# Row maxima of two heads side by side in the halves of TensorE's array, from stacks stored ready made

### Which function is being tuned?

```python
HEADS = 16                       # Dh = 8, B, T, C = 8, 512, 128
q = split_heads(_binlinear(x, Wq, bq))
k = split_heads(_binlinear(x, Wk, bk))
v = split_heads(_binlinear(x, Wv, bv))
att = jnp.einsum('bhtd,bhsd->bhts', q, k) * scale
att = jax.nn.softmax(att, axis=-1)
y = jnp.einsum('bhts,bhsd->bhtd', att, v)
```

### What does the change do?

The mx pass uses the first 64 of the 72 rows. A fill is now one block of 128 queries for two heads, head u of the pair in rows 64u to 64u+63 of the array, in place of two blocks of queries for one head. For this the third and fourth head of each group of four have their stack in rows 64 to 127 and 0 to 7, with the two rows for the maximum in rows 8 and 9; rows 10 to 63 hold zeros, and their st matmul goes over 128 rows. The stacks are written to DRAM with their repetition, in nine stores of 128 KB each for q and for k, and loaded in three transfers per group and tensor. The maximum's rows take four transfers per group in place of two. The ones and zeros come by DMA from two small tiles that GpSimd sets, in place of memsets of 32 rows of the k stacks. The store of k moves from the end of a batch's transfers to behind the first spread_max of the next.

```diff
@@ -27,7 +27,8 @@
 MROW = PROD
 M_PARTS = 2
 STACK = PROD + M_PARTS
-ONES0 = 64
+COPIES = PARTS * PARTS
+HALF = 64
 SCALE = float(DH) ** -0.5
 EPS = 1e-5
 U32 = mybir.dt.uint32
@@ -94,6 +95,8 @@
+        no_rows = sb("no_rows", [P, 2 * T], BF16)
+        one_rows = sb("one_rows", [P, 2 * T], BF16)
...
-        q_dram = [nc.dram_tensor(f"q_parts{i}", (PARTS, DH, H, T), BF16).ap() for i in range(2)]
+        q_dram = [nc.dram_tensor(f"q_rows{i}", (PROD, H, T), BF16).ap() for i in range(2)]
-        k_dram = [nc.dram_tensor(f"k_parts{i}", (H, DH, PARTS, T), BF16).ap() for i in range(2)]
+        k_dram = [nc.dram_tensor(f"k_rows{i}", (PROD, H, T), BF16).ap() for i in range(2)]
...
-        ROW_DMAS = 16 * M_PARTS
+        ROW_DMAS = 16 * 2 * M_PARTS
...
@@ -343,7 +347,7 @@
         def fill_of(f):
 
             b, g = f // (2 * HG * G), f // (2 * HG) % G
-            return Batch(b), g, f // 2 % HG, f % 2
+            return Batch(b), g, f // TT % 2, f % TT
 
         def fills_at(b, n):
@@ -359,7 +363,7 @@
 
         def all_stored(b, i):
 
-            return (16 * PARTS, 16)[i] * (b.n + 2)
+            return 16 * COPIES * (b.n + 2)
 
         def first_part(dve, b, i, done):
@@ -384,11 +388,21 @@
 
             return vs[i][:].rearrange("p t (y r s) e -> p (t y) r s e", y=YG, r=2)[:, :, r, :, V_STEP * r:V_STEP * (r + 1)]
 
-        two_ones = 1.0 + 0x3F80 * 2.0 ** -23
-
-        def fill_keys(eng, i):
-
-            eng.memset(ks[i][ONES0:ONES0 + 32].rearrange("p h t -> p (h t)").bitcast(F32), two_ones).then_inc(key_ones[i], 1)
+        def store_copies(eng, b, i, h0, h1):
+
+            dram, stored = ((q_dram, q_stored), (k_dram, k_stored))[i]
+            for r in range(COPIES):
+                part = (r % PARTS, r // PARTS)[i]
+                eng.dma_start(dram[b.par][DH * r:DH * (r + 1), h0:h1, :].rearrange("d h t -> h d t"),
+                              qk_parts[i][DH * h0:DH * h1, part, :]).then_inc(stored, 16)
+
+        def load_rows(eng, b, i, g):
+
+            dram, dst = ((q_dram, qs), (k_dram, ks))[i]
+            low, up = slice(HG * g, HG * g + 2), slice(HG * g + 2, HG * g + 4)
+            eng.dma_start(dst[b.par][0:PROD, low, :], dram[b.par][:, low, :]).then_inc(stack_loaded[b.par][g], 16)
+            eng.dma_start(dst[b.par][HALF:P, up, :], dram[b.par][0:HALF, up, :]).then_inc(stack_loaded[b.par][g], 16)
+            eng.dma_start(dst[b.par][0:PROD - HALF, up, :], dram[b.par][HALF:PROD, up, :]).then_inc(stack_loaded[b.par][g], 16)
 
         def fill_values(eng, i):
@@ -429,40 +443,31 @@
                     for g in range(G):
                         hold(sp, stack_loaded[b.par][g], STACK_DMAS * b.half)
                 sp.wait_ge(parts_ready, 2 * b.n + i + 1)
-                if i == 0:
-                    for j in range(PARTS):
-                        sp.dma_start(q_dram[b.par][j].rearrange("d h t -> h d t"), qk_parts[0][:, j, :]).then_inc(q_stored, 16)
-                else:
-                    sp.dma_start(k_dram[b.par].rearrange("h d i t -> (h d) i t"), qk_parts[1][:]).then_inc(k_stored, 16)
-
-            def store_q_heads(h0, h1):
-
-                for j in range(PARTS):
-                    sp.dma_start(q_dram[0][j][:, h0:h1, :].rearrange("d h t -> h d t"), qk_parts[0][DH * h0:DH * h1, j, :]
-                                 ).then_inc(q_stored, 16)
-
-            def load_q_stack(b, g):
+                store_copies(sp, b, i, 0, H)
+
+            def load_fixed(i):
+
+                for t in (qs[i], ks[i]):
+                    upper = t[:].rearrange("p (g s) t -> p g (s t)", s=HG)[:, :, 2 * T:]
+                    sp.dma_start(upper[MROW + HALF - P:HALF], no_rows[MROW + HALF - P:HALF, :].unsqueeze(1).to_broadcast(
+                        [P - MROW, G, 2 * T])).then_inc(fixed_loaded[i], 16)
+
+            def load_ones(i):
+
+                sp.wait_ge(fixed_loaded[i], 32)
+                for u in range(2):
+                    row = (MROW + HALF * u) % P
+                    half = ks[i][:].rearrange("p (g s) t -> p g (s t)", s=HG)[:, :, 2 * T * u:2 * T * (u + 1)]
+                    sp.dma_start(half[row:row + M_PARTS], one_rows[row:row + M_PARTS, :].unsqueeze(1).to_broadcast(
+                        [M_PARTS, G, 2 * T])).then_inc(fixed_loaded[i], 16)
+
+            def load_stack(b, g):
 
                 if b.const >= 2:
                     hold(sp, pv_done, SLOTS * (b.n - 1))
-                elif g == 0:
-                    sp.wait_ge(key_ones[b.par], 1)
-                if b.const > 0 or g > 0:
-                    sp.wait_ge(q_stored, all_stored(b, 0))
-                for i in range(PARTS):
-                    sp.dma_start(qs[b.par][i:PROD:PARTS, HG * g:HG * (g + 1), :],
-                                 q_dram[b.par].rearrange("j d h t -> (j d) h t")[:, HG * g:HG * (g + 1), :]
-                                 ).then_inc(stack_loaded[b.par][g], 16)
-
-            def load_stack(b, g):
-
-                load_q_stack(b, g)
-                sp.wait_ge(k_stored, all_stored(b, 1))
-                for j in range(PARTS):
-                    r = j * PARTS * DH
-                    sp.dma_start(ks[b.par][r:r + PARTS * DH, HG * g:HG * (g + 1), :],
-                                 k_dram[b.par].rearrange("h d i t -> (d i) h t")[:, HG * g:HG * (g + 1), :]
-                                 ).then_inc(stack_loaded[b.par][g], 16)
+                for i in range(2):
+                    sp.wait_ge((q_stored, k_stored)[i], all_stored(b, i))
+                    load_rows(sp, b, i, g)
 
             def store_modulation():
@@ -484,9 +489,11 @@
             def spread_max(b, g, done):
 
                 sp.wait_ge(misc_free, done + 1)
-                for k in range(M_PARTS):
-                    sp.dma_start(qs[b.par][MROW + k:MROW + k + 1, HG * g:HG * (g + 1), :].rearrange("p h (t q) -> p (h t) q", t=TT),
-                                 m_rows[g % 2][:, k, :]).then_inc(m_row_loaded[g % 2], 16)
+                for u in range(2):
+                    for k in range(M_PARTS):
+                        row, h0 = (MROW + HALF * u) % P + k, HG * g + 2 * u
+                        sp.dma_start(qs[b.par][row:row + 1, h0:h0 + 2, :].rearrange("p h (t q) -> p (h t) q", t=TT),
+                                     m_rows[g % 2][2 * TT * u:2 * TT * (u + 1), k, :]).then_inc(m_row_loaded[g % 2], 16)
 
             def load_x_again(b):
@@ -494,22 +501,27 @@
                     sp.wait_ge(stats2_ready, TT * b.n)
                 sp.dma_start(x_ep[:], x[bass.ds(b.n, 1)].rearrange("o (t p) c -> p (o t) c", p=P)).then_inc(x_ep_loaded, 16)
 
+            sp.wait_ge(rows_set, 2)
+            load_fixed(0)
             load_x(B1)
+            load_ones(0)
             sp.wait_ge(parts_ready, 1)
-            store_q_heads(0, HG)
-            sp.wait_ge(q_stored, 16 * PARTS)
-            load_q_stack(B0, 0)
-            store_q_heads(HG, H)
+            store_copies(sp, B0, 0, 0, HG)
+            sp.wait_ge(q_stored, 16 * COPIES)
+            load_rows(sp, B0, 0, 0)
+            store_copies(sp, B0, 0, HG, H)
             for g in range(1, G):
                 load_stack(B0, g)
+            load_fixed(1)
             load_x(B1.plus(1))
+            load_ones(1)
             spread_max(B0, 0, use(AHEAD, "m0"))
-            for i in range(2):
-                store_parts(B1, i)
+            store_parts(B1, 0)
 
             def body(b, first, last):
                 spread_max(b, 1, use(b, "m1"))
                 if not last:
+                    store_parts(b.plus(1), 1)
                     load_stack(b.plus(1), 0)
                 load_x_again(b)
                 spread_max(b, 2, use(b, "m2"))
@@ -533,8 +545,6 @@
                 if not last:
                     spread_max(b.plus(1), 0, use(b, "m0"))
                     load_stack(b.plus(1), 3)
-                if b.const < B - 2:
-                    store_parts(b.plus(2), 1)
 
             batches(body)
...
+            pool.memset(no_rows[:], 0.0).then_inc(rows_set, 1)
+            pool.memset(one_rows[:], 1.0).then_inc(rows_set, 1)
...
-            fill_keys(pool, 1)
-            pool.wait_ge(key_ones[1], 1)
...
@@ -780,15 +790,11 @@
             evacuate_v(B0, use(AHEAD, "v_0"))
 
             act.wait_ge(parts_ready, 2)
-            act.dma_start(k_dram[0][0:HG].rearrange("h d i t -> (h d) i t"), qk_parts[1][0:HG * DH]).then_inc(k_stored, 16)
+            store_copies(act, B0, 1, 0, HG)
             project_in(B1, use(AHEAD, "ln1_1"))
-            act.wait_ge(key_ones[0], 1)
-            act.wait_ge(k_stored, 16)
-            for j in range(PARTS):
-                r = j * PARTS * DH
-                act.dma_start(ks[0][r:r + PARTS * DH, 0:HG, :], k_dram[0].rearrange("h d i t -> (d i) h t")[:, 0:HG, :]
-                              ).then_inc(stack_loaded[0][0], 16)
-            act.dma_start(k_dram[0][HG:H].rearrange("h d i t -> (h d) i t"), qk_parts[1][HG * DH:P]).then_inc(k_stored, 16)
+            act.wait_ge(k_stored, 16 * COPIES)
```

(32 more changed lines are left out.)

### Where does the old version spend its time?

One profiled execution on the slowest core, in us unless ns is written; L12 is line 12 of the kernel. 1 busy time (PEld: TensorE's weight loads), 2 busy tenths in 40 slices (PEclk: granted clock), 3 DMA queues, 4 the chain that ended last, 5 costly groups with the idle time before them and its releaser, 6 DMA issues.

```text
span 756.0 us, 13020 instructions
## 1 busy us (share of the span) xinstructions
PE 638.7 (84%) x3650; PEld 300.0 (40%) x3651; DVE 520.4 (69%) x1176; ACT 408.6 (54%) x845; POOL 269.6 (36%) x316
## 2 busy tenths in 40 slices
PE   4679999998997999899899899989998977788820
PEld 1322223333333333233233233222465977777720
DVE  6469888896886788688588778863467644444417
ACT  2225777865775676476467567658541444434410
POOL 7030041414406144241422503213433445555445
PEclk9959999999999899799799989989999999999975
DMA  3432232222232232122212212103202222222239
GB/s 87 112 91 67 54 102 67 81 60 82 61 96 81 61 92 76 52 72 70 81 47 80 84 46 56 50 27 127 73 1 73 68 64 64 66 64 63 65 99 246
DMA packets 65332, 56.81 MB, mean 75 GB/s; under 512 B 10069, under 2 KB 59639, under 8 KB 65280
## 3 DMA queue, kind: packets, MB, share of 16 engines
q1 hardware_dynamic: 60268, 46.63, 22.4%
q0 software_dynamic: 4352, 8.47, 3.3%
q10 hardware_dynamic: 660, 1.09, 0.5%
HBM read 38.43 MB, written 17.98 MB: 75 GB/s over the span
## 4 chain that ended last, share of the span: by engine, by line
PE 64%; DVE 17%; issue 7%; ACT 6%; DMA 3%; SPq 2%; POOL 0%; another core or an unknown queue 0%; DVEq 0%; ACTq 0%; POOLq 0%
PE pv L1370 13%; PE st L1359 13%; PE mx L1344 12%; PE st L1529 11%; DVE neg_max L942 9%; ACT pt L755 4%; PE misc L1246 3%; PE mx L1466 2%; PE pv L1538 2%; PE misc L1538 2%; PE misc L1276 2%; PE misc L1282 1%; PE st L1476 1%; DVE ln L906 1%; DVE vs L1190 1%
## 5 line engine op out<-in xcount | busy, mean ns | idle before, releaser
L755 ACT ACTIVATE pt<-st 128x512 f32<-128x512 f32 x496 | 282.3, 598 | 164.1 <-PE st L1359 138.7
L942 DVE TENSOR_REDUCE neg_max<-mx 128x2 f32<-128x1024 f32 x256 | 305.3, 1216 | 92.4 <-PE mx L1344 79.1
L1359 PE MATMUL st<-qs,ks 74*128 74x512 bf16 x496 | 177.8, 399 | 28.8 <-issue 15.7
L1344 PE MATMUL mx<-ks,qs 72*128 72x512 bf16 x512 | 164.7, 405 | 14.9 <-DVE neg_max L942 11.3
L1370 PE MATMUL pv<-pt,vs 128*32 128x512 f32 x1024 | 142.5, 630 | 0.4 <-ACT pt L755 0.4
L1359 PEld LDWEIGHTS st<-qs,ks 74*128 74x128 bf16 x496 | 40.8, 100 | 175.0 <-ACT pt L755 104.4
L697 POOL DMA_INDIRECT results<-qs,home_u x72 | 71.6, 994 | 80.9 <-ACT qs L869 64.8
L1529 PE MATMUL st<-vs 128*128 128x128 f32 x576 | 78.3, 279 | 20.9 <-DVE vs L1190 17.4
L658 POOL DMA_INDIRECT routed<-rec,row_u x64 | 63.5, 992 | 66.0 <-DVE row_u L1023 48.1
L1344 PEld LDWEIGHTS mx<-ks,qs 72*128 72x128 bf16 x512 | 48.9, 102 | 82.1 <-DVE neg_max L942 28.4
L1529 PEld LDWEIGHTS st<-vs 128*128 128x128 f32 x576 | 69.9, 192 | 25.4 <-ACT vs L856 17.0
(11 more groups left out here) (175 smaller groups left out, 686.0 us busy)
## 6 DMA issues: line engine op xcount, KB each, us to landing
qs<-q_parts SPq DMA_DIRECT2D x96, 96.0 KB
ks<-k_parts SPq DMA_DIRECT2D x93, 96.0 KB
ks<-routed SPq DMA_DIRECT2D x72, 65.0 KB
q_parts<-qk_parts SPq DMA_DIRECT2D x21, 128.0 KB
k_parts<-qk_parts SPq DMA_DIRECT2D x7, 384.0 KB
x_in<-L_attn_x SPq DMA_DIRECT2D x8, 256.0 KB, 3.5
x_ep<-L_attn_x SPq DMA_DIRECT2D x8, 256.0 KB, 3.3
qs<-results SPq DMA_DIRECT2D x8, 256.0 KB, 4.8
```

The costliest lines, as they stand in the source:

```text
L755: act.activation(pt[n % 2][:, hh, :], score_bank(b, n, hh), ACT.Exp, scale=SCALE).then_inc(exp_done, 1)
L942: dve.tensor_reduce(neg_max[g % 2][:, hh, 2 * half:2 * half + 2], mx_bank[half][:], AX_X, ALU.max, negate=True).then_inc(mx_free, 1)
L1344: last = pe.matmul(mx_bank[half][:, t, :], qs[b.par][0:PROD, h, q0:q0 + P], ks[b.par][0:PROD, h, :], start=True, stop=True)
L1359: pe.matmul(score_bank(b, n, hh), ks[b.par][0:STACK, h, j * P:(j + 1) * P], qs[b.par][0:STACK, h, :], start=True, stop=True).then_inc(st_f ...
```

### What were the times without the change?

| | |
|---|---|
| median of three runs | 762.39 us |
| the profiled execution's own time | 757.75 us |
| its span | 756.0 us |
| PE busy | 638.7 us (84%) |
| DVE busy | 520.4 us (69%) |
| ACT busy | 408.6 us (54%) |
| mx matmuls, L1344 | 512, busy 164.7 us, mean 405 ns |
| st matmuls, L1359 | 496, busy 177.8 us, mean 399 ns |
| pv matmuls, L1370 | 1024, busy 142.5 us |
| neg_max reductions, L942 | 256, busy 305.3 us, mean 1216 ns |
| chain that ended last | PE 64%, DVE 17%, issue 7%, ACT 6%, DMA 3%, SyncE's queue 2% |

### Did it help?

Slower: a run takes 2.1% more time than it did.

The changed kernel takes 777.95 us (median of four runs, 776.59 to 779.88) against 762.93 us for the kernel before beside it: a ratio of 1.021, 95% interval 1.0158 to 1.0262. It is slower, by some 2%.

A forecast was written before the change was run, and what follows sets the result against it. TensorE was taken as nearly full where the change acts, with VectorE allowing only a moderate gain. From 762 us, 18 less for the maxima pairs and 6 more for the start gave 750 us, 8 times in 10 between 722 and 775.

The forecast's parts named there:

- the start: Before the first load: nine stores add about 4 us, the fixed rows some 2 more; 6 us slower in the sum.
- the pairs of maxima matmuls: Maxima matmuls on TensorE: 0.07 us saved per pair after changes of the array's shape, 18 us over 256 pairs.
- TensorE bounds the batches: Where the change acts TensorE is nearly full, so how long a pair of maxima matmuls holds it is what matters.
- the two matmuls run side by side: Maxima pairs of 64 rows each may overlap as pv's heads seem to: at best about 0.21 us less per pair.
- The window quoted for a full TensorE: Profile window where the change acts: TensorE busy 58.46 us of 60, VectorE second at 49.98.
- The prediction's way to the other side: Both shape switches cost the whole 0.21 us, dearer start and longer store bursts stay: 770 us; slower by over 1% 0.28.
- later stores go out with slots to spare: Stores after the start go out between deadlines with slots to spare; no time was added for them.

### Why was the prediction wrong?

The main cause of the slower time is the start. The first matmul that needs the maxima came at 64.0 us instead of 46.5, 17.5 of the 20.8 us by which the profiled span grew. With the copies written by three stores in place of nine, to another layout in DRAM (one stride covers head and channel, where there was one for each), and the first maxima rows sent early, it came at 48.4, and the kernel took 755.86 us against 761.62 before. Two terms of the forecast failed: the start, put at 6 us more, and the pairs of maxima matmuls, put at 18 us less, which gained 5 us at most.

- **That TensorE bounds the batches, and that the two matmuls run side by side: right as far as tested.** With both matmuls of a pair in the lower half of the array, one after the other, the batches took 543.6 us instead of 491.7: the overlap saves 0.20 us a pair, where 0.21 was forecast as the most, and a longer step on TensorE is paid in full. (The window quoted for a full TensorE, 58.46 us busy of 60, was the fullest; in those from 200 to 500 us it was busy 54 to 55.)
- **That the pairs leave 18 us after two changes of the array's shape each: wrong, a term that was sized too large.** I had read 0.08 us for a change, which with both paid in full leaves 0.05 a pair, and took 0.07, as if part were hidden. Nothing was hidden: the st step ahead of a pair went from 0.23 to 0.31 us, and the pair's step fell only from 0.43 to 0.32, so by these steps 0.03 us is left. With both matmuls in turn in one half, the batches took 52.8 us more than with both over rows 0 to 71, which needs no change of shape: 0.21 us a pair, as much as the overlap saves. With that whole shape in place of the overlap the time rose by 0.8%, some 5 us or 0.02 a pair, but the profiled batches didn't grow (490.8 us against 491.7). So in place of 18 us stands a gain between nothing and 5. The prediction's way to the other side, that the changes of shape cost the whole 0.21 us, had this step right. The Trainium skill, TensorEngine Tiling (Array Packing), Key Properties, says that a change of the tiling mode drains the engine, while different tiles can run in parallel; the times here fit both, with the 0.20 us saved by the overlap and the 0.21 us a pair that the other shape cost.
- **That the start grows by 6 us: wrong, and the step that made the kernel slower.** I counted nine stores against three on SyncE alone, about 4 us, and 2 for the fixed rows (the zeros and ones), for which I had no row. Three things were missed. The timeline of TensorE at the start, before and after:

```profile
29.77 1.89 PE L1344 MATMUL mx<-ks,qs 72*128 72x512 bf16 x4 [3.14 <-DMA ks<-k_parts]
...
42.45 0.42 PE L1289 MATMUL misc<-ident,neg_max 128*16 128x128 f32 x1
46.53 1.03 PE L1359 MATMUL st<-qs,ks 74*128 74x512 bf16 x2 [3.66 <-DMA qs<-m_rows]
```

```profile
36.13 1.04 PE L1348 MATMUL mx<-ks,qs 64*128 64x512 bf16 x4 [3.56 <-DMA ks<-k_rows]
41.65 2.07 PE L1281 MATMUL misc<-hT,wT 128*128 128x512 f32 x2 [4.49 <-ACT qk_f L749]
...
52.80 0.38 PE L1294 MATMUL misc<-ident,neg_max 128*16 128x128 f32 x1
64.02 1.01 PE L1364 MATMUL st<-qs,ks 74*128 74x512 bf16 x2 [10.84 <-DMA qs<-m_rows]
```

  ScalarE issues nine stores of k ahead of the first loads of k, which went out at 32.18 us instead of 24.50; the first maxima matmuls, which wait for them, began at 36.1 instead of 29.8. ScalarE's second nine held up its next evacuations (qk_f), so that the first maxima were transposed at 52.8 instead of 42.5, another 4 us. And the first maxima rows stood behind a wait of 7.3 us for zeros that only the second batch needs; sent ahead of them, with nothing else altered, they brought the first st to 57.9 and the time from 777.95 to 772.53 us. Together 6.4 + 4.0 + 7.1 = 17.5 us.
- **That later stores go out with slots to spare: wrong once.** SyncE issues in program order. At the end of the first batch VectorE had the next maxima rows ready at 115.7 us (115.46 + 0.28), but SyncE first waited for q and issued its nine stores. Timelines of VectorE, of SyncE's queue and of TensorE in the changed kernel:

```profile
115.46 0.28 DVE L959 TENSOR_TENSOR m_rows<-misc,m_rows 16x128 bf16<-16x128 f32 x1
```

```profile
118.00 6.86 SPq L396 DMA_DIRECT2D q_rows<-qk_parts  x9
124.90 2.78 SPq L495 DMA_DIRECT2D qs<-m_rows  x4
```

```profile
128.81 0.59 PE L1364 MATMUL st<-qs,ks 74*128 74x512 bf16 x2 [3.83 <-issue]
```

  TensorE stood for 3.83 us ahead of the matmul that needs these rows. The wait is 2.72 us with nine stores in the layout that issues quicker, and no such pause is in the trace with three.

So in place of -18 and +6 the profiled spans show +17.5 for the start, +3.0 for the batches, whatever the pairs gained included, and 0.3 behind them: 756.0 to 776.8. What the batches lost is seen in TensorE's pauses of over 2 us after the first st: they add up to 26.1 us in seven, against 9.1 in three before. One of them is the wait above. The others come soon after a batch's beginning, and TensorE, ScalarE and VectorE all stand in them; the longest was 5.11 us (TensorE, changed kernel), and with nine stores in the other layout 2.89:

```profile
393.88 1.10 PE L1364 MATMUL st<-qs,ks 74*128 74x512 bf16 x2 [5.11 <-ACT pt L765]
```

```profile
250.15 0.61 PE L1366 MATMUL st<-qs,ks 74*128 74x512 bf16 x1 [2.89 <-issue]
```

With that layout the pauses add up to 12.9 us and the batches take 482.4, though as many stores write as many bytes. In the four profiles with the layout of the change they are 19.8 to 26.1 us, in the three with the other 5.4 to 13.5. So these pauses go with the layout of the copies in DRAM; what in it holds the engines, the stores or the loads, isn't settled.

### What carries over to other kernels?

Before two small matmuls are set side by side, take the changes of the array's shape round them into the sum: here one pair between two matmuls of the whole array saved 0.20 us and paid as much for two changes of shape. That it pays where several such pairs follow one another is likely by these numbers, but no run tried it. Count a transfer by the issue time of its queue as well as its bytes, and look at what stands behind it on that queue: here nine small stores ahead of a load, of an evacuation, or of a row that TensorE waits for, cost more than the whole gain of the matmuls. Where copies are wanted, choose the layout in DRAM so that one stride covers the rows of a store, and let one transfer with a repeated source write several copies: together this took the changed kernel with its first maxima rows sent early from 772.53 to 755.86 us.

### What did the runs show that was not expected?

- A store's issue time goes by its form more than by its bytes. Where head and channel need a stride each in DRAM, nine stores took 5.4 to 6.9 us to issue on SyncE at 128 KB each and 5.78 us at 32 KB; where one stride covers both, 4.3 to 5.6 us at 128 KB and 4.07 us at 32 KB. Three stores that write three copies of these 32 KB each took 1.92 us, no more than three single stores of the kernel before (2.07 us).
- The zeros for one pair of buffers (one q and one k stack), two transfers issued in 0.9 us each, landed 7.3 us after the second began to be issued. Loads of the stacks had been issued just ahead of them, so how much of it is the zeros' own isn't known.
- The kernel with three stores is a little faster than the kernel before although the pairs hardly gain: with both matmuls of a pair in the whole shape its batches took 482.9 us, against 488.7 in the kernel before. The granted clock was 0.96 against 0.94 there; what else shortened them was not tried.
